# Statistics of the first four tiles in two pairs, and the first chunk's units ahead of the second chunk's transposes

### What does this kernel compute?

```python
def _layernorm(x, axis=-1, eps=1e-05):
    m = jnp.mean(x, axis=axis, keepdims=True)
    v = jnp.var(x, axis=axis, keepdims=True)
    return (x - m) / jnp.sqrt(v + eps)
...
    # _L1_xattn_ref, x is the normalised input
    qkv = (x @ w_qkv.T).reshape(B, N, 3, H, D).transpose(2, 0, 3, 1, 4)
    q, k, v = (qkv[0], qkv[1], qkv[2])
...
    x = x + jnp.tanh(g_xattn[0]) * _L0_xattn_ref(_layernorm(x, axis=-1), ctx_2048, ...)
    x = x + jnp.tanh(g_ffn[0]) * _L0_ffn_ref(_layernorm(x, axis=-1), ...)
    x = x + jnp.tanh(g_xattn[1]) * _L1_xattn_ref(_layernorm(x, axis=-1), ctx_2048, ...)
    x = x + jnp.tanh(g_ffn[1]) * _L1_ffn_ref(_layernorm(x, axis=-1), ...)
```

### What was edited?

The statistics of tiles 0 and 1 are closed first and those of tiles 2 and 3 after them, so that there are five parts in place of four chunks (`parts_of`); `chunk_moments` and `chunk_shift` now call versions that take a range of tiles. VectorE's order in the opening is rewritten: the combination of tiles 4 to 7 is interleaved with the shifts of the second pair and with the copies of v of chunk 0. On TensorE the transposes of chunk 1 stand behind the units of chunk 0, and no longer ahead of them. ScalarE runs root, norm and copy for the two pairs and for chunk 1, and then goes into its loop over the chunks, as before.

```diff
--- before.py
+++ after.py
@@ -488,7 +488,11 @@
 
 def chunk_moments(ch, v, e, c):
 
-    tiles = slice(c * CHUNK, (c + 1) * CHUNK)
+    return tile_moments(ch, v, e, slice(c * CHUNK, (c + 1) * CHUNK))
+
+
+def tile_moments(ch, v, e, tiles):
+
     st = e.stats[:, tiles, :]
     t = [e.tmp[:, n, tiles] for n in range(4)]
     v.tensor_tensor(t[0], st[:, :, 1], st[:, :, 4], ALU.add)
@@ -500,7 +504,11 @@
 
 def chunk_shift(ch, v, e, c):
 
-    tiles = slice(c * CHUNK, (c + 1) * CHUNK)
+    return tile_shift(ch, v, e, slice(c * CHUNK, (c + 1) * CHUNK))
+
+
+def tile_shift(ch, v, e, tiles):
+
     ch(v.reciprocal(e.rstd[:, tiles], e.std[:, tiles]))
     return v.scalar_tensor_tensor(e.shift[:, tiles], e.tmp[:, 0, tiles], -0.5, e.rstd[:, tiles], ALU.mult, ALU.mult)
 
@@ -1394,6 +1402,7 @@
     e.unit_done = unit_done
     U = 4
     CH = NTOK // HB
+    parts_of = [(0, 2), (2, 4)] + [(c * U, (c + 1) * U) for c in range(1, NTOK // HB)]
     kp = e.kp.rearrange("c (k p) b t -> k p b c t", p=P)
     SCALE = (float(HD) ** -0.5, 1.0)
     XB, VB, UB = 0, 2, 4
@@ -1463,34 +1472,36 @@
                 for k in range(DK):
                     last = nc.tensor.matmul(ps[:, VB + i % 2, 0:D], e.xT_a[:, c % 2, k, u * P:(u + 1) * P], e.wqkvT[:, k, 2 * D:3 * D], start=(k == 0), stop=(k == DK - 1))
                 last.then_inc(v_raw, 1)
-            if c + 1 < CH:
+            if 0 < c < CH - 1:
                 turn(c + 1)
             for n in range(4):
                 pe.wait_ge(left1, c * 4 + n + 1)
                 for k in range(DK):
                     last = nc.tensor.matmul(ps[:, UB + n, :], e.wqkvT[:, k, n * P:(n + 1) * P], e.xT_a[:, c % 2, k, :], start=(k == 0), stop=(k == DK - 1))
                 last.then_inc(unit_raw, 1)
+            if c == 0:
+                turn(1)
 
     def scalar(act):
         for n, (src, rows, dst) in enumerate(wturn):
             act.wait_ge(w_raw, n + 1)
             nc.scalar.activation(dst, ps[:, XB + n % NTR, 0:rows], ACT.Copy).then_inc(w_done, 1)
 
-        def root(c):
-            act.wait_ge(var_ready, c + 1)
-            nc.scalar.activation(e.std[:, c * CHUNK:(c + 1) * CHUNK], e.ve[:, c * CHUNK:(c + 1) * CHUNK], ACT.Sqrt).then_inc(std_ready, 1)
-
-        def norm(c):
-            act.wait_ge(shift_ready, c + 1)
-            for u in range(U):
-                i = c * U + u
-                if c > 0:
+        def root(n):
+            tiles = slice(*parts_of[n])
+            act.wait_ge(var_ready, n + 1)
+            nc.scalar.activation(e.std[:, tiles], e.ve[:, tiles], ACT.Sqrt).then_inc(std_ready, 1)
+
+        def norm(n):
+            act.wait_ge(shift_ready, n + 1)
+            for i in range(*parts_of[n]):
+                if i >= U:
                     act.wait_ge(xT_raw, i - U + 1)
-                nc.scalar.activation(e.xn_a[:, u, :], e.x[:, i, :], ACT.Identity, scale=e.rstd[:, i:i + 1], bias=e.shift[:, i:i + 1]).then_inc(xn_ready, 1)
-
-        def copy(c):
-            for u in range(U):
-                i = c * U + u
+                nc.scalar.activation(e.xn_a[:, i % U, :], e.x[:, i, :], ACT.Identity, scale=e.rstd[:, i:i + 1], bias=e.shift[:, i:i + 1]).then_inc(xn_ready, 1)
+
+        def copy(n):
+            for i in range(*parts_of[n]):
+                c, u = divmod(i, U)
                 act.wait_ge(xT_raw, i + 1)
                 nc.scalar.activation(e.xT_a[:, c % 2, :, u * P:(u + 1) * P], ps[:, XB + i % 2, 0:D].rearrange("p (k t) -> p k t", k=DK), ACT.Copy).then_inc(xT_ready, 1)
 
@@ -1510,18 +1521,18 @@
 
         first_parts(-1, CL)
         second_parts(-1, CL)
-        for c in range(2):
-            root(c)
-            norm(c)
-            copy(c)
+        for n in range(3):
+            root(n)
+            norm(n)
+            copy(n)
         for c in range(CH):
             first_parts(c, HB)
             if c + 2 < CH:
-                root(c + 2)
+                root(c + 3)
             second_parts(c, HB)
             if c + 2 < CH:
-                norm(c + 2)
-                copy(c + 2)
+                norm(c + 3)
+                copy(c + 3)
 
     def vector(dve):
         v = nc.vector
@@ -1541,13 +1552,14 @@
             for i in tiles:
                 dve.wait_ge(added, i + 1)
                 ins = v.bn_stats(e.stats[:, i, :], e.x[:, i, :])
-            if i % CHUNK == CHUNK - 1:
-                ch(ins)
-                chunk_moments(ch, v, e, c).then_inc(var_ready, 1)
-
-        def shifts(c):
-            dve.wait_ge(std_ready, c + 1)
-            chunk_shift(ch, v, e, c).then_inc(shift_ready, 1)
+            for part in parts_of:
+                if part[1] == i + 1:
+                    ch(ins)
+                    tile_moments(ch, v, e, slice(*part)).then_inc(var_ready, 1)
+
+        def shifts(n):
+            dve.wait_ge(std_ready, n + 1)
+            tile_shift(ch, v, e, slice(*parts_of[n])).then_inc(shift_ready, 1)
 
         def left(c, n, w):
 
@@ -1557,20 +1569,27 @@
             v.scalar_tensor_tensor(e.left[:, n, 0:w], ps[:, UB + n, 0:w], SCALE[n // DK] if c >= 0 else 1.0, e.parts[c % 2][:, n, 0, 0:w],
                                    ALU.mult, ALU.subtract).then_inc(left1, 1)
 
-        def values(c):
-            for u in range(U):
+        def values(c, tiles=range(U)):
+            for u in tiles:
                 i = c * U + u
                 dve.wait_ge(v_raw, i + 1)
                 v.tensor_copy(e.v_all[:, i // TPB, 1 + i % TPB, :], ps[:, VB + i % 2, 0:D]).then_inc(v_done, 1)
 
         for n in range(4):
             left(-1, n, CL)
-        for c in range(2):
-            i = c * CHUNK
-            combined(c, (i, i + 1))
-            combined(c, (i + 2, i + 3))
-            shifts(c)
-        values(0)
+        combined(0, (0, 1))
+        combined(0, (2,))
+        shifts(0)
+        combined(0, (3,))
+        combined(1, (4,))
+        shifts(1)
+        combined(1, (5,))
+        values(0, (0, 1))
+        combined(1, (6,))
+        values(0, (2,))
+        combined(1, (7,))
+        values(0, (3,))
+        shifts(2)
         for c in range(CH):
             i = (c + 2) * CHUNK
             if c + 2 < CH:
@@ -1584,7 +1603,7 @@
             left(c, 2, HB)
             left(c, 3, HB)
             if c + 2 < CH:
-                shifts(c + 2)
+                shifts(c + 3)
             if c + 1 < CH:
                 values(c + 1)
```

### What did one profiled run look like?

How to read it: one execution, slowest core, us unless ns; L and a number is a source line. 1 busy time by engine, 2 the same in 40 slices (tenths; PEclk the granted TensorE clock), 3 DMA queues, 4 the chain that set the end, 5 groups by cost and what they waited for, 6 DMA issues and landing times. The chain is left out here.

```text
span 1285.1 us, 23766 instructions
## 1 busy us (share of the span) xinstructions
PE 1125.4 (88%) x6987; PEld 741.2 (58%) x6988; DVE 740.3 (58%) x1961; ACT 604.5 (47%) x1442; POOL 338.8 (26%) x538
## 2 busy tenths in 40 slices
PE   4866999999996989999999999998762799999990
PEld 2766999999994432333333333332450599998980
DVE  6551222222225677888888888883259655554556
ACT  2641121222224524677777777777552433333345
POOL 2002222222210256111110111101000566433755
PEclk9957999999997976999999999999875699999995
DMA  4556667666644373042140430405310599999984
GB/s 139 168 182 224 233 212 244 213 233 224 224 166 147 102 145 52 2 52 34 20 52 2 52 47 7 53 1 122 84 58 0 160 301 298 288 265 250 321 261 135
DMA packets 145438, 185.59 MB, mean 144 GB/s; under 512 B 18182, under 2 KB 119552, under 8 KB 145210
## 3 DMA queue, kind: packets, MB, share of 16 engines
q1 hardware_dynamic: 131658, 151.20, 42.4%
q0 software_dynamic: 11376, 31.08, 8.0%
q10 hardware_dynamic: 2304, 2.10, 0.5%
HBM read 141.29 MB, written 42.83 MB: 143 GB/s over the span
## 5 line engine op out<-in xcount | busy, mean ns | idle before, releaser
L2005 DVE TENSOR_REDUCE arena<-ps 128x1 f32<-128x512 f32 x512 | 327.9, 683 | 60.9 <-PE ps L1845 57.7
L1976 ACT ACTIVATE arena<-ps 128x512 f32<-128x512 f32 (+1 forms) x576 | 301.7, 598 | 128.4 <-PE ps L1886 127.7
L1886 PE MATMUL ps<-arena 99*128 99x512 bf16 (+1 forms) x576 | 216.1, 387 | 3.1 <-ACT arena L1976 2.7
L1845 PE MATMUL ps<-arena 96*128 96x512 bf16 x512 | 204.5, 402 | 4.8 <-DVE arena L2005 3.4
L1886 PEld LDWEIGHTS ps<-arena 99*128 99x128 bf16 (+1 forms) x576 | 57.0, 101 | 174.3 <-ACT arena L1976 136.4
L1875 PE MATMUL ps<-arena 128*17 128x512 f32 (+1 forms) x1152 | 153.3, 604 | 2.1 <-ACT arena L1976 1.0
L1022 PEld LDWEIGHTS ps<-scratch,arena 128*128 128x128 f32 x1248 | 146.7, 193 | 3.6 <-issue 1.7
L1022 PE MATMUL ps<-scratch,arena 128*128 128x128 f32 x1248 | 147.2, 277 | 1.1 <-ACT scratch L1056 1.1
L1223 PE MATMUL ps<-scratch,arena 128*128 128x128 f32 x1140 | 145.3, 278 | 2.8 <-DVE scratch L1326 2.8
L1035 PE MATMUL ps<-arena,scratch 128*128 x624 | 141.0, 379 | 0.0
L1223 PEld LDWEIGHTS ps<-scratch,arena 128*128 128x128 f32 x1140 | 137.1, 194 | 3.5 <-DVE scratch L1326 3.2
(11 more groups left out here) (328 smaller groups left out, 1323.3 us busy)
## 6 DMA issues: line engine op xcount, KB each, us to landing
arena<-in_L_ffn_W SPq DMA_DIRECT2D x47, 1024.0 KB, 5.5
arena<-in_L_ffn_w SPq DMA_DIRECT2D x190, 192.0 KB
y<-arena SPq DMA_DIRECT2D x38, 320.0 KB, 5.6
y<-ysb SPq DMA_DIRECT2D x95, 128.0 KB
arena<-k_parts SPq DMA_DIRECT2D x48, 137.6 KB, 5.0
arena<-q_parts SPq DMA_DIRECT2D x96, 64.0 KB, 5.7
arena<-y SPq DMA_DIRECT2D x16, 256.0 KB, 5.9
arena<-in_L_ffn_w SPq DMA_DIRECT2D x8, 512.0 KB, 10.1
```

The lines of the kernel that those rows point to most:

```text
L1845: nc.tensor.matmul(ps[:, MAXB + pos % NMAXB, :], e.q_aug[u][0:QROWS, c, h, t * P:(t + 1) * P], e.k_aug[u][0:QROWS, h, CL + k * HB:CL + (k ...
L1886: nc.tensor.matmul(ps[0:rows, SB + n % NSB, :], e.k_aug[u][0:AROWS, h, k0:k0 + rows], e.q_aug[u][0:AROWS, c, h, :], start=True, stop=True) ...
L1976: nc.scalar.activation(e.prob[s % 2][0:rows, h, :], ps[0:rows, SB + (s * GH + h) % NSB, :], ACT.Exp).then_inc(p_ready, 1)
L2005: v.tensor_reduce(e.mx[:, c, h, t, k:k + 1], ps[:, MAXB + pos % NMAXB, :], AX.X, ALU.max).then_inc(max_done, 1)
```

### What were the times without the change?

| | |
|---|---|
| median of three runs | 1282.61 us |
| lowest, highest | 1281.89, 1283.9 us |
| profiled execution, its own time | 1286.93 us |
| its span in the profile | 1285.1 us |
| mean granted TensorE clock | 0.919 |
| TensorE matmul busy | 1125.4 us (88%) |
| VectorE busy | 740.3 us (58%) |
| ScalarE busy | 604.5 us (47%) |
| GpSimd busy | 338.8 us (26%) |

### What did the forecast say?

The prediction took TensorE to bound the stage from its first products to its last unit. A second block of units 6.7 us later plus 1.3 us for the clock made 8.0 us, 1290.6 us in all, range 1286.8 to 1293.5.

### Did it help?

New time over old: 1.0069, so slower.

The changed kernel takes 1291.95 us (median of ten runs, 1286.95 to 1294.82) against 1282.75 us for the kernel before in the same session (ten runs, 1279.81 to 1286.46). The ratio is 1.0069, 95% interval 1.0051 to 1.0086: 6.5 to 11.0 us slower, 8.9 us by the ratio.

The account below looks back on a forecast made before the run.

Parts of the forecast that it names:

- main step: ScalarE, chunk 0: copies of chunk 1's transposes, now behind all four units, precede any first part; it starts 6.8 us later.
- delay of the first part: VectorE's remainders to chunk 1's v copies, 7.5 us, then 3.8 us to the second block of units, starting 6.7 us later.
- VectorE catching up: VectorE, combinations done while waiting, recovers the delay: end about 1 us earlier, 1281.6 us; over 0.2% faster had chance 0.03.
- later chunks: Chunks behind the second block of units, bound by TensorE: they don't take back its 6.7 us delay.
- The opening: Chunk 0's v on TensorE: starts about 1 us later, at 410.7, ends at 416.8; units end near 423.8.
- forecast of 6.8 us for the first part: ScalarE, chunk 0's units: their first part starts near 425.7 instead of 418.94.
- The clock: TensorE, ahead of chunk 1's third v tile: some 6 us idle lowers the granted clock, adding 1.3 us.

### Why was the prediction right, and where its steps were off?

The changed kernel took 1291.95 us against 1282.75 (ratio 1.0069, interval 1.0051 to 1.0086), and the prediction said 1290.6, slower, by 8.0 us. Its main step held; the sizes of two others were off in opposite directions and cancelled, so that 8.0 us in the sum and 8.0 us in the trace agree in part by luck; and one part of the change it didn't see as a cost.

**The main cause is ScalarE's program order.** A unit is a 128x512 block of q or k that TensorE makes, and its first part is the bf16 copy that ScalarE takes of it before VectorE can form the remainder. The prediction said that ScalarE copies chunk 1's transposes before it writes the first part of any unit, and that these transposes now come behind all four units. In the trace the four units are ready one after another from about 416.7 us on, and ScalarE writes their first parts in one block at 423.76. With those first parts put ahead of the copies, and nothing else altered, the kernel took 1285.83 us (ratio to before 1.0030, 1.0014 to 1.0046), and the attention behind the stage started 3.0 us later than before instead of 8.0. With the new TensorE order and that ScalarE order on the kernel before, the time was 1283.17 us beside 1283.12 (ratio 0.9997, 0.9978 to 1.0015). So TensorE's order cost through ScalarE, and within this interval nothing besides. The Trainium skill, "Trainium Architecture — The Big Picture", section "Inside one NeuronCore", says that each engine has an instruction stream of its own and that the engines synchronise only through semaphores. The trace agrees: ScalarE waited 2.35 us in front of a copy while finished units, whose first parts come later in its stream, stood ready.

**The wait was passed on nearly in full.** The prediction carried the delay of the first part through VectorE's remainders to its copies of chunk 1's v, which TensorE waits for before the third v tile, and from there to the second block of units. It gave little chance to VectorE catching up. Measured after the load of the first expert rows, which the change doesn't touch, the first part came 5.7 us late (27.84 against 22.17), the v copies 5.5, the second block 7.8, the attention 8.0. The later chunks didn't take it back, as forecast.

**The opening was mis-sized.** The prediction had v of chunk 0 start about 1 us later and the units end near 423.8. Counted after the load, v started only 0.4 us later (13.30 against 12.91), and the units ended at 26.1 us where the prediction's 423.8 is 27.0. That is the term in which the forecast of 6.8 us for the first part was 1.1 us too long. That v gained nothing from the pairs was seen rightly: the first root came 6.28 us after the load in place of 8.90, but TensorE transposes all four tiles before any v.

**The clock was mis-sized the other way.** The prediction gave the idle stretch of TensorE 1.3 us by way of a lower clock. TensorE waited 6.47 us, the granted clock was 0.50 from 430 to 437 us, and the way from VectorE's copy to the second units took 6.18 us where it had taken 3.82: 2.4 us. With that wait filled with six products that nothing reads, the clock stayed at 1.00 and the way took 3.77 us. 0.50 is the lower of the two levels, 1.2 GHz. The Trainium skill, "TensorE: Matmul & The Clock Gate", section "What's actually happening", puts it that "the default state is throttled, and activity releases the throttle"; these two traces agree, 0.50 behind the wait and 1.00 with it filled.

**What the prediction left out.** It took TensorE's order as the one costly part. With that order undone in the changed kernel and the rest left, the kernel still took 1290.36 us (ratio 1.0059, 1.0039 to 1.0080). VectorE's new order puts three of the four v copies of chunk 0 between the statistics of chunk 1; VectorE stands 2.23 + 1.28 us in front of copies that aren't ready, chunk 1 is normalised 21.7 us after the load instead of 15.4, and TensorE waits 3.30 us for it. With these copies moved behind the statistics as well, the time was 1285.62 us (ratio 1.0019, 1.0001 to 1.0036). In the changed kernel this second cost is nearly hidden: the units of chunk 0 run from 414.95 to 421.98 us, and chunk 1's normalised tiles, which TensorE needs only behind them, are done by 419.88. That is why TensorE's order alone cost 6.2 us (an estimated 7.4 with v of chunk 0 as slow as before), the rest of the change alone 6.3, and both together 8.0. Once the first parts stand ahead on ScalarE, VectorE's opening shows again: it is what was left of the loss, 3.0 us, and with VectorE's old opening nothing was left.

**What stays open.** The stage accounts for 8.0 us in one profiled execution each; the times say 6.5 to 11.0. v of chunk 0 alone took between 4.68 and 6.04 us in executions with the same work, by when the clock rose, so an instant of one trace is good to about 1.4 us. Whole executions of the kernel before ranged from 1279.81 to 1286.46 us in one session, and no trace here says where that comes from. With the closing in pairs and its single-tile combinations kept, but TensorE's order and VectorE's v copies as before, the stage was 0.5 us longer in the trace and the kernel 0.1 to 4.6 us slower by the times; no more can be said.

### What carries over to other kernels?

When work moves on one engine, go through the program of each engine that consumes it and look for what now stands in front of something urgent: here a swap on TensorE that brought the units 1.2 us forward put the first use of them 5.7 us back, since ScalarE's order had not been changed with it. An experiment that undoes one half of a change can leave the loss standing through the other half; run each half alone as well before a half is called innocent. And add to a new wait on TensorE what the lower clock takes behind it: 2.4 us on top of 5.5 here.

### What did the runs show of the hardware?

A short wait of TensorE can be followed by the lower clock. In the changed kernel with ScalarE's first parts ahead of its copies, a wait of 2.14 us went with a clock of 0.50 from 427 to 430 us, and the v products behind it took 3.62 us in place of 1.96. Waits of 1.25 us, which the kernel before has ahead of the third v tile of chunks 1 and 2, left them at 1.96 and 1.97. Each is one execution. The v products of chunk 0, all behind an idle stretch of TensorE, took 4.68, 4.95, 5.11, 5.89, 5.94, 5.96 and 6.04 us in the traces of seven of the kernels. The granted clock rose from 0.50 to 1.00 about 2.1 us after their start in the shortest case and about 4.9 us after it in the longest: the instant shifts by 2.8 us between executions, and the time by half of that, 1.4 us.
